# Second expert layer of a one-core network: first half's logits in two idle PSUM banks, running sums as scans, rings of six blocks

## The diff under test

It has four parts, all in this layer.

* The first half's logits go to other PSUM tiles (`logits_in`): rows 0 and 1 to `px`, rows 2 and 3 to `pg`, which are idle until the first block. `xT` has two buffers. So turn u+1 waits only for the copy of turn u (`xT_ready`), and TensorE's program puts it ahead of logits u. The second half keeps `pt` and the wait for `logits_taken`.
* VectorE takes the first half's logits two rows at a time.
* In `route`, for both halves, each of the two running sums is one scan instruction. A tile `keep` of ones with a zero at each expert's first tile starts the sum anew for each expert; GpSimd fills it with two more memsets, and VectorE and TensorE wait for all eight constants at the start.
* The rings `xs` and `ys` have six blocks in place of eight, which pays for the second `xT` buffer. `slot` shares the memory of `filled`.

```diff
-    RING = 8
+    RING = 6
-        xT = sb("xT", [P, KC, SEQ])
+        xT = sb("xT", [P, 2, KC, SEQ])
+        slot = filled[:, :, :].rearrange("p e t -> p (e t)").rearrange("p (t e) -> p t e", e=E)
+        keep = sb("keep", [P, E, TILES])
+        def logits_in(u):
+            h, g = u // ROWS, u % ROWS
+            if h > 0:
+                return pt[:, 0, 0:TPB * E]
+            return (px[:, :], pg[:, 0, :])[g // 2][:, g % 2 * TPB * E:(g % 2 + 1) * TPB * E]
...
             def turn_input(u):
-                wait_from(pe, logits_taken, u)
-                if g == 0:
-                    wait_from(pe, counts_taken, h)
+                wait_from(pe, xT_ready, u)
+                if h > 0:
+                    pe.wait_ge(logits_taken, u)
+                    pe.wait_ge(counts_taken, h)
...
             def turn_block(m):
+                if m == 0:
+                    pe.wait_ge(logits_taken, ROWS)
...
+            turn_input(0)
             for u in range(ROWS):
-                turn_input(u)
+                if u + 1 < ROWS:
+                    turn_input(u + 1)
                 logits(u)
...
             def copy_input(u):
-                act.activation(xT[:, :, :], pt[:, :, :], ACT.Copy).then_inc(xT_ready, 1)
+                wait_from(act, logits_ready, u - 1)
+                act.activation(xT[:, u % 2, :, :], pt[:, :, :], ACT.Copy).then_inc(xT_ready, 1)
...
-            def take_logits(u):
-                dve.wait_ge(logits_ready, u + 1)
-                dve.tensor_copy(logit[:, own, :], pt[:, 0, 0:TPB * E].rearrange("p (j e) -> p j e", e=E)).then_inc(logits_taken, 1)
+            def take_logits(u, n):
+                dve.wait_ge(logits_ready, u + n)
+                for i in range(n):
+                    at_row = slice((u % ROWS + i) * TPB, (u % ROWS + i + 1) * TPB)
+                    dve.tensor_copy(logit[:, at_row, :], logits_in(u + i).rearrange("p (j e) -> p j e", e=E)).then_inc(logits_taken, 1)
...
-                chain.mark(dve.tensor_copy(running[:, :, 0], inner[:, :, 0]))
-                for t in range(1, TILES):
-                    chain.wait()
-                    chain.mark(dve.tensor_tensor(running[:, :, t], running[:, :, t - 1], inner[:, :, t], ALU.add))
+                chain.link(dve.tensor_tensor_scan(by_tile(running), by_tile(keep), by_tile(inner), 0.0, ALU.mult, ALU.add))
...
-                chain.link(dve.tensor_copy(count[:, 1, :], count[:, 0, :]))
-                for e in range(1, E):
-                    chain.link(dve.tensor_tensor(count[:, 1, e:e + 1], count[:, 1, e - 1:e], count[:, 0, e:e + 1], ALU.add))
+                chain.link(dve.tensor_tensor_scan(count[:, 1, :], ones[:, 0:E], count[:, 0, :], 0.0, ALU.mult, ALU.add))
...
+                group = 2 if h == 0 else 1
-                for g in range(ROWS):
-                    take_logits(ROWS * h + g)
+                for g in range(0, ROWS, group):
+                    take_logits(ROWS * h + g, group)
```

More of the change, by code:

```diff
@@ L2041, in expert_mlp_layer @@
         running = sb("running", [P, E, TILES])
-        slot = sb("slot", [P, TILES, E])
         slotf = sb("slotf", [P, PICKS, TILES])
@@ L2107, in _ @@
             pool.memset(before[:, :], 0.0).then_inc(consts, 1)
-            pool.wait_ge(consts, 5)
+            pool.memset(keep[:, :, :], 1.0).then_inc(consts, 1)
+            pool.wait_ge(consts, 6)
+            pool.memset(keep[:, :, 0:1], 0.0).then_inc(consts, 1)
             pool.affine_select(out=before[:, :], in_=before[:, :], compare_op=ALU.is_ge, fill=1.0, base=0,
@@ L2153, in logits @@
                     for k in range(KC):
-                        last = pe.matmul(pt[:, 0, j * E:(j + 1) * E], xT[:, k, j * P:(j + 1) * P], wr[:, k, :],
+                        last = pe.matmul(logits_in(u)[:, j * E:(j + 1) * E], xT[:, u % 2, k, j * P:(j + 1) * P], wr[:, k, :],
                                          start=k == 0, stop=k == KC - 1)
@@ L2159, in counts @@
                 pe.wait_ge(hot_ready, h + 1)
+                pe.wait_ge(xT_ready, ROWS * (h + 1))
                 for i, left in enumerate((before, ones)):
@@ L2197, in _ @@
             pe.wait_ge(loaded, 16)
-            pe.wait_ge(consts, 6)
+            pe.wait_ge(consts, 8)
+            turn_input(0)
             for u in range(ROWS):
-                turn_input(u)
+                if u + 1 < ROWS:
+                    turn_input(u + 1)
                 logits(u)
@@ L2296, in _ @@
             chain = Chain(dve, chain_dve)
-            dve.wait_ge(consts, 3)
+            dve.wait_ge(consts, 8)
             def stats_of(tiles, own):
@@ L2330, in prepare @@
                 stats_of([source[:, t, :] for t in range(TILES // SUBS)], mine)
-            def take_logits(u):
-                own = slice(u % ROWS * TPB, (u % ROWS + 1) * TPB)
-                dve.wait_ge(logits_ready, u + 1)
-                dve.tensor_copy(logit[:, own, :], pt[:, 0, 0:TPB * E].rearrange("p (j e) -> p j e", e=E)).then_inc(logits_taken, 1)
-                dve.wait_ge(logits_taken, u + 1)
+            def take_logits(u, n):
+                own = slice(u % ROWS * TPB, (u % ROWS + n) * TPB)
+                dve.wait_ge(logits_ready, u + n)
+                for i in range(n):
+                    at_row = slice((u % ROWS + i) * TPB, (u % ROWS + i + 1) * TPB)
+                    dve.tensor_copy(logit[:, at_row, :], logits_in(u + i).rearrange("p (j e) -> p j e", e=E)).then_inc(logits_taken, 1)
+                dve.wait_ge(logits_taken, u + n)
                 for t in range(own.start, own.stop):
@@ L2356, in route @@
                 total = running[:, :, TILES - 1]
-                chain.mark(dve.tensor_copy(running[:, :, 0], inner[:, :, 0]))
-                for t in range(1, TILES):
-                    chain.wait()
-                    chain.mark(dve.tensor_tensor(running[:, :, t], running[:, :, t - 1], inner[:, :, t], ALU.add))
-                chain.wait()
+                by_tile = lambda t: t[:, :, :].rearrange("p e t -> p (e t)")
+                chain.link(dve.tensor_tensor_scan(by_tile(running), by_tile(keep), by_tile(inner), 0.0, ALU.mult, ALU.add))
                 chain.link(dve.tensor_tensor(filled[:, :, :], total.unsqueeze(2).broadcast_to([P, E, TILES]),
```

## The computation

```python
def _L1_ffn_ref(x, router_w, w1, w2):
    tokens = x.reshape(-1, hidden)
    logits = tokens @ router_w.T
    topv, topi = jax.lax.top_k(logits, K)                       # K = 2 of 8 experts
    w = jax.nn.softmax(topv, axis=-1)
    gate = jnp.zeros((T, n_experts)).at[jnp.arange(T)[:, None], topi].add(w)
    for e in range(n_experts):
        h = jax.nn.gelu(tokens @ w1[e].T, approximate=False)    # 256 -> 512
        out = out + gate[:, e:e + 1] * (h @ w2[e].T)            # 512 -> 256
...
x = x + _layernorm(_L1_ffn_ref(_layernorm(x, axis=-1), ...), axis=-1)
```

## The kernel as it stood

| what | value |
|---|---|
| median of three executions | 6376.76 us |
| the profiled execution | 6378.35 us, of which the span on the core is 6376.5 us |
| first half, statistics to last xn | about 3939.6 to 3997.4 us |
| first half, turns and logits (TensorE) | 3983.50 to 4011.16 us |
| first half, route (VectorE) | 4012.51 to 4024.57 us |
| first half, scatter (GpSimd) | 4024.85 to 4065.2 us |
| block loop of both halves (TensorE) | 4068.70 to 4435.7 us |
| last gathers and combine | 4438.81 to 4493.9 us |

### One profiled run, no edit

The page is one execution under the profiler, slowest core; times in us unless marked ns, Lnnn a source line. Parts: engine busy times, 40 slices in busy tenths (PEclk is TensorE's granted clock), DMA queues, the critical chain, the costliest instruction groups (busy, mean ns, idle before and its releaser), DMA issues. The chain is left out here.

```text
span 6376.5 us, 68071 instructions
## 1 busy us (share of the span) xinstructions
PE 4369.1 (69%) x19525; PEld 2303.3 (36%) x19724; DVE 4616.7 (72%) x10426; ACT 2877.2 (45%) x5656; POOL 2875.3 (45%) x2084
## 2 busy tenths in 40 slices
PE   4400100898857998898899884598488887488884
PEld 2200000555533333333333332365234333244443
DVE  6699998554267999999999997412666665555557
ACT  3222222113436666666666652343244443277770
POOL 1289898002336887887888883122311110000000
PEclk7655555898878999999999998699688888699997
DMA  0200000002523444444444444132322220244431
GB/s 32 79 0 0 1 0 0 15 0 62 162 81 116 142 146 137 144 149 146 142 147 150 143 149 145 63 94 78 96 72 64 72 64 17 45 74 71 67 48 34
DMA packets 288202, 517.40 MB, mean 81 GB/s; under 512 B 36815, under 2 KB 197262, under 8 KB 287598
## 3 DMA queue, kind: packets, MB, share of 16 engines
q1 hardware_dynamic: 262510, 467.06, 25.3%
q0 software_dynamic: 12288, 33.57, 1.6%
q10 hardware_dynamic: 13056, 12.59, 0.6%
HBM read 428.82 MB, written 84.28 MB: 80 GB/s over the span
## 5 line engine op out<-in xcount | busy, mean ns | idle before, releaser
L1873 POOL TENSOR_TENSOR scans_G<-scans_G,scans_Cs 128x1024 f32<-128x1024 f32 x512 | 1226.1, 2399 | 357.1 <-DVE scans_G L1949 353.8
L1949 DVE TENSOR_TENSOR_SCAN scans_G<-scans_dA,scans_B 128x1024 f32<-128x1024 f32 x512 | 1169.4, 2284 | 58.9 <-ACT scans_dA L1723 7.0
L1571 PE MATMUL scans_py<-scans_G,ident 128*128 128x512 f32 x2048 | 988.2, 606 | 8.4 <-POOL scans_G L1873 5.6
L1723 ACT ACTIVATE scans_dA<-scans_delta,scans_A 128x511 f32<-128x511 f32 x1024 | 669.1, 717 | 250.3 <-DVE scans_G L1949 248.8
L1941 DVE TENSOR_TENSOR scans_B<-scans_B,scans_du 128x1024 f32<-128x1024 f32 x512 | 617.9, 1207 | 3.0 <-PE scans_B L1559 1.6
L1571 PEld LDWEIGHTS scans_py<-scans_G,ident 128*128 128x128 f32 x2048 | 391.9, 193 | 370.8 <-issue 284.0
L1559 PE MATMUL scans_B<-scans_parts,scans_pick 128*128 128x512 bf16 x940 | 292.2, 386 | 224.2 <-DVE scans_G L1949 218.1
L3283 DVE CUSTOM_DVE_ANT_0 causal_prob<-causal_far,causal_pscore 128x384 f32<-128x384 f32 (+3 forms) x512 | 243.5, 485 | 277.3 <-PE causal_pscore L3046 268.3
L480 PE MATMUL scan_pk<-ident,qkv 64*128 64x64 f32 x384 | 51.9, 317 | 542.9 <-ACT scan_kqv L508 509.9
L525 ACT ACTIVATE scan_seen<-scan_states 128x1024 f32<-128x1024 f32 x128 | 131.1, 1024 | 617.4 <-DVE scan_states L637 470.8
L2808 ACT ACTIVATE lsh_prob<-lsh_pscore,lsh_top 128x512 f32<-128x512 f32 x256 | 175.9, 687 | 459.7 <-DVE lsh_top L2887 458.9
(11 more groups left out here) (470 smaller groups left out, 10323.8 us busy)
## 6 DMA issues: line engine op xcount, KB each, us to landing
scans_Cs<-c_rows SPq DMA_DIRECT2D x512, 512.0 KB, 3.7
lsh_stack<-lsh_query_parts SPq DMA_DIRECT2D x256, 128.0 KB, 3.0
causal_stack<-qk_parts SPq DMA_DIRECT2D x256, 128.0 KB, 6.9
lsh_others<-lsh_angles SPq DMA_DIRECT2D x64, 256.0 KB, 4.2
sorted_x<-scan_blank SPq DMA_DIRECT2D x2, 6144.0 KB
moe_xs<-sorted_x SPq DMA_DIRECT2D x48, 256.0 KB, 3.3
moe_sorted_y<-moe_ys ACTq DMA_DIRECT2D x48, 256.0 KB, 3.7
qk_parts<-causal_parts SPq DMA_DIRECT2D x24, 512.0 KB, 4.2
```

Of the source, the lines that this page charges most:

```text
L1571: done = pe.matmul(py[:, c % 2, :], core.ident[:, :], G[:, s % REUSE, i, :], start=False, stop=q == NQ - 1 and i == Q - 1)
L1723: done = act.activation(dA[:, s % RING, i, 1:], delta[:, p, c, 1:], ACT.Exp, scale=A[:, side(b), c, Q * q + i:Q * q + i + 1])
L1873: pool.tensor_tensor(G[:, s % REUSE, :, :], G[:, s % REUSE, :, :], Cs[:, s % RING, :, :], ALU.mult).then_inc(hc_ready, 1)
L1949: dve.tensor_tensor_scan(flat(G[:, s % REUSE, :, :]), flat(dA[:, s % RING, :, :]), flat(B[:, s % 2, :, :]), 0.0, ALU.mult, ALU.add).then_i ...
```

## Timing with the edit

New time over old: 0.9978, so close to no change.

| | us |
|---|---|
| before, median of 22 runs | 6376.53 (6362.05 to 6386.38) |
| after, median of 22 runs | 6362.47 (6355.82 to 6370.22) |
| ratio, 95% interval | 0.9978 (0.9972 to 0.9985) |
| profiled execution of after: own time, span | 6361.1, 6359.3 |
| forecast (range) | 6361.4 (6358 to 6368) |

The change makes the kernel faster by 14.1 us, between 9.6 and 17.9 by the interval; 15.4 were forecast. The totals of one kernel scatter by 14 and 24 us, more than any term of the sum, so the terms are read from the stages of the layer, in one profiled execution of each kernel.

The account below looks back on a forecast made before the run. The prediction took one chain to bound the layer: first-half turns, logits and route run alone, then the second half's route adds a 4.37 us wait. Terms: 5.7 - 1.0 + 4.2 + 4.2 + 2.3 = 15.4 us, giving 6361.4 us, range 6358 to 6368.

Parts of the forecast that it names:

- turns and logits: First half on TensorE: turns no longer wait behind logits, so the last logits end 5.7 us earlier.
- two rows at once: VectorE behind the first half's last logits: taking two rows in place of one costs 1.0 us.
- scans, first half: First half's route on VectorE: scans in place of copies and adds bring the slots 4.2 us earlier.
- second half's wait: TensorE's 4.37 us wait for the second half's first load falls to about 0.2, a gain of 4.2 us.
- clock behind it: Second half's first block: the clock stays at 2.4 GHz after the shorter wait, a gain of 2.3 us.
- rings, and the rest: Six-block load and store rings, extra memsets, constants' wait and fewer semaphores: no change in time.
- The 0.25 us of wait for row 2: First half: TensorE reaches turn 2 at 3991.57, row 2's scaled tiles come by 3991.8, so it waits 0.25 us.
- The rival that the clock rises: First half's unbroken turns and logits: TensorE granted 2.4 GHz from turn 2, 6 us more gain, 6355 us; 6% chance.
- the 2.8: Second half's first block, transposes to hidden rows' transposes: 4.73 us against the usual 1.94, so 2.8 us more.

Follow-up runs that it names:

- the run with the products ahead: The changed kernel with 14 unused float32 identity products on TensorE right ahead of the first half's first turn; one run, 6374.61 us.
- The putting back of the adds: The changed kernel with the chains of adds in place of the scans in the second half's route alone; 6366.75 us, ratio 0.998.
- the earlier counts: The kernel before with the second half's counts after block 23 in place of 25; 6365.39 us against 6374.13, ratio 0.9988.
- the counts after block 22: The changed kernel with the second half's counts issued after block 22 in place of 25; one run, 6357.44 us.
- the run of the ring alone: The kernel before with RING = 6 in place of 8 and nothing else changed; 6372.64 us, ratio 0.9986.
- the ring of four: The changed kernel with RING = 4 in place of 6; one run, 6729.32 us.
- the scaling: The changed kernel with ScalarE's second-half scaling cut into two-instruction pieces, turns from block 14, counts after 22; 6336.87 us against 6372.0 for the kernel before, ratio 0.9937.
- a ring of five: The changed kernel with RING = 5 in place of 6; one run, 6366.15 us.

## Review

### Why the prediction was right

| term | forecast | measured |
|---|---|---|
| turns and logits | -5.7 | 27.66 to 21.94: -5.72 |
| two rows at once | +1.0 | 1.35 to 2.27: +0.92 |
| scans, first half | -4.2 | 12.06 to 7.85: -4.21 |
| second half's wait | -4.2 | 6.26 to 2.02: -4.24 |
| clock behind it | -2.3 | 4.73 to 2.66: -2.07 |
| rings, and the rest | 0 | -0.5 at the layer's end, +1.2 elsewhere in the loop |
| layer | -15.4 | -14.67 |

* **Turns and logits.** The model was the first expert layer, and the stretch from turn 1's start on is here 4014.61 - 3995.82 = 18.79 us, there 18.65. The 0.25 us of wait for row 2 that was added did not come, though: there is no bracket at turn 2.
* **Clock in that run.** The windows of the first expert layer said 0.50, and 0.50 it is. The rival that the clock rises did not occur. The Trainium skill, "TensorE: Matmul & The Clock Gate", section "What's actually happening", has activity release the half clock; this trace does not agree here, with 18.14 us of 19.00 busy by the profile at 0.50, nor does the run with the products ahead, which began at a granted 0.97 and fell to 0.50.
* **Scans.** 0.42 and 0.17 us, as scaled from the first layer's scans. In a plain copy on VectorE 128 elements take 0.29 us (4019.33) and 8 take 0.17, 1.0 ns an element; in the scan 0.42 and 0.17, 2.1 ns. The Trainium skill, "DVE: opcode table, instruction layouts, handler registers and perf-mode slots", section "6. Datapath and trigger behaviour", has this instruction at half throughput; by that the trace agrees.
* **Second half's wait.** The putting back of the adds shows that it was the route, and the earlier counts that only the moment matters at which the route ends.
* **Clock behind it.** Here 0.23 us were missed. The prediction let some of the 2.8 stay as a gap behind a wait, and so it was: 0.41 us of "issue". With the counts after block 22 that gap goes too. That TensorE's sequencer starts anew in it, as the prediction put it, no run shows.
* **Rings.** No load in the loop came late, as forecast. Six blocks also shorten the layer's end by 0.5 us, in the run of the ring alone as well; why is not shown.
* **Not foreseen** were the 1.2 us elsewhere in the loop. The block behind the first wait for ScalarE took 7.38 us in this profiled run and 6.74 in the run with the products ahead of turn 0, whose loop has the same code; the kernel before gives 7.10 and 6.83. It is scatter of one execution, not a cost of the change, as far as these runs tell.
* **The total.** The median came within 1.1 us of the forecast. With 14 to 24 us of scatter in the totals that closeness is partly luck; the terms carry the account.

### What to carry to other kernels

A step that stands alone on the path pays for every microsecond; the same step beside other work pays only through its end, and there it may be cheaper to start it earlier (one number, 7.3 us) than to shorten it. A wait of TensorE costs more than its length, since the work behind it can run at half clock (0.56 behind the second half's wait, 0.50 in the ring of four): price both, the wait and the block after it. Before trimming a small wait, list all waits of the loop by size: here the three for ScalarE were worth some 22 us and the one that the change removed 6.

### What the runs showed that was not expected

* What follows a wait of 3 us or more cost half to three quarters of the wait: 2.07 us behind the 4.24 that the change removed, 154 behind 214.5 with a ring of four, some 8.9 behind 12.9 at the scaling. With a ring of five the waits were under 1 us, the clock stayed at 1.00, and what came beside them cost more than the waits: 6.9 us for 2.0.
* After 14 float32 products of 128 columns the granted clock was 0.97 at the first turn, and it was back at 0.50 before the second, within 1.87 us of idle time between the two.
* ScalarE's scalings take 1.09 us for two in a row and 7.96 for sixteen, so cutting them up costs 0.1 us a piece, which idle time covered.
